# Attention rounds in whole units, and norms applied in smaller pieces, in a sandwich-norm layer

## The diff under test

In the attention heads, the uses of the two score slots stand in another order, so that the scores come in eight pairs, the sums are made in round 4 and the guard in round 10 in the second slot. The key-value unit is computed whole in the even rounds, the query parts are spread by a new list, and the scores of the next tile stand ahead of sums and guard. Of the guard's four matmuls two go; GpSimd adds the squares ahead of them instead. VectorE's and ScalarE's work is at other rounds. The weight casts of the layers are issued over 26 heads instead of 32, and the first two weight pieces load ahead of the end of the attention.

In the layers, x is added one piece of 512 columns a unit with its statistics right behind it, the sum is stored in quarters, and the second norm is applied in quarters in the block that follows. The output pieces of the first half stand in the units 3 to 7 of blocks 0 to 6 of stage 3. In the last block each row tile runs through both halves of the contraction at once and is normalized, added and stored while the next tile is computed.

```diff
-    USES = ["S0", "S1", "SUM"] + [f"S{r}" for r in range(2, 11)] + ["GUARD"] + [
-        f"S{r}" for r in range(11, 16)]
-    FIRST, SECOND = (0, 3, 5, 7, 9, 12, 14), (1, 4, 6, 8, 10, 13, 15)
-
-    QSTART = [0, 3, 5, 7, 10, 12, 15, 17, 19, 22, 24, 27, 29, 31, 34, 36, 36]
+    USES = [f"S{r}" for r in range(0, 6)] + ["SUM"] + \
+        [f"S{r}" for r in range(6, 12)] + ["GUARD"] + \
+        [f"S{r}" for r in range(12, 16)]
+
+    QROUNDS = [6, 1, 1, 4, 2, 1, 2, 1, 1, 5, 4, 1, 3, 2, 2, 0]
+    QSTART = [sum(QROUNDS[:r]) for r in range(KT + 1)]
     QCOL = [2 * ND, 2 * ND, 0, 0, ND, ND]
 
+    def slot(use):
+        return USES.index(use) % 2
+
     def slot_of(r):
-        return USES.index(f"S{r}") % 2
+        return slot(f"S{r}")
...
-        if r in SECOND:
+        if r % 2 == 1:
             t_nope(t, h, r, False).then_inc(s_sc, 1)
             return
         t_slot_free(t, h, f"S{r}")
         t_nope(t, h, r, True)
         t_rope(t, h, r, False).then_inc(s_sc, 1)
-        if r in FIRST:
-            t_slot_free(t, h, f"S{r + 1}")
-            t_rope(t, h, r + 1, True)
+        t_slot_free(t, h, f"S{r + 1}")
+        t_rope(t, h, r + 1, True)
...
-        g = SL[0]
-        t.matmul(g[:, 0:S // 8], ones128, sq_k, start=True, stop=False)
-        t.matmul(g[:, 0:S // 8], ones128, sq_kr, start=False, stop=True)
-        t.matmul(g[:, 512:512 + Q // 8], ones128, sq_q, start=True, stop=False)
-        t.matmul(g[:, 512:512 + Q // 8], ones128, sq_qr,
-                 start=False, stop=True).then_inc(s_gmm, 1)
+        g = SL[slot("GUARD")]
+        t.matmul(g[:, 0:S // 8], ones128, sq_k, start=True, stop=True)
+        t.matmul(g[:, 512:512 + Q // 8], ones128, sq_q,
+                 start=True, stop=True).then_inc(s_gmm, 1)
...
-                if r == 1 and h >= 1:
+                if r + 1 < KT:
+                    t_scores(t, h, r + 1)
+                elif h + 1 < NH:
+                    t_scores(t, h + 1, 0)
+                if r == 4 and h >= 1:
                     t_slot_free(t, h, "SUM")
                     t_sums(t, h - 1)
                 if r == 10 and h + 1 < NH:
                     t_guard(t, h + 1)
-                if r + 1 < KT:
-                    t_scores(t, h, r + 1)
-                elif h + 1 < NH:
-                    t_scores(t, h + 1, 0)
-                if h + 1 < NH:
+                if h + 1 < NH and r % 2 == 0:
                     t_kv_half(t, h + 1, r)
+                    t_kv_half(t, h + 1, r + 1)
...
-                if r == 1 and h >= 1:
-                    s_sum_log(s, h - 1)
                 if r + 1 < KT:
                     s_exps(s, h, r + 1)
                 elif h + 1 < NH:
                     s_exps(s, h + 1, 0)
-                if r % 2 == 1 and h + 1 < NH:
+                if r == 4 and h >= 1:
+                    s_sum_log(s, h - 1)
+                if r % 2 == 0 and h + 1 < NH:
                     s_kv_out(s, h + 1, r // 2)
-                if r == 1 and h >= 1:
+                if r == 10 and h >= 1:
...
-                if r in (4, 9, 14) and pn < NP:
-                    v_query_out(v, pn, 3 * (h % 2) + r // 5)
-                if r == 10 and h + 1 < NH:
+                if r in (1, 9, 14) and pn < NP:
+                    v_query_out(v, pn, 3 * (h % 2) + (1, 9, 14).index(r))
+                if r == 9 and h + 1 < NH:
                     v_guard(v, h + 1)
-                if r == 3 and h >= 1:
+                if r == 11 and h >= 1:
                     v_head_out(v, h - 1)
                 if r + 1 < KT:
                     v_add(v, h, r + 1)
-                if 11 <= r <= 14 and h % 2 == 0 and pn < NP:
-                    v_rope(v, pn, r - 11)
+                for part in range(4):
+                    if (9, 11, 16, 17)[part] == 16 * (h % 2) + r and pn < NP:
+                        v_rope(v, pn, part)
...
+        g.wait_ge(s_gch, 4 * h + 2)
+        g.tensor_tensor(out=sq_q, in0=sq_q, in1=sq_qr, op=ALU.add).then_inc(s_gch, 1)
         g.wait_ge(s_kve, 8 * h + 4)
-        g.wait_ge(s_gch, 2 * h + 2)
+        g.wait_ge(s_gch, 4 * h + 3)
         ks = k_nT[h % 2][:, 0:S:8]
-        g.tensor_tensor(out=sq_k, in0=ks, in1=ks, op=ALU.mult).then_inc(s_sqk, 1)
+        g.tensor_tensor(out=sq_k, in0=ks, in1=ks, op=ALU.mult).then_inc(s_gch, 1)
+        g.wait_ge(s_gch, 4 * h + 4)
+        g.wait_ge(s_sqkr, 2)
+        g.tensor_tensor(out=sq_k, in0=sq_k, in1=sq_kr, op=ALU.add).then_inc(s_sqk, 1)
...
+    CAST = [min(NH, h + h // 4) for h in range(NH + 1)]
...
-            g_cast_piece(g, h)
+            for piece in range(CAST[h], CAST[h + 1]):
+                g_cast_piece(g, piece)
...
+    def wplace(pc):
+        return (pc + 1) % 3
+
+    OUT_AT = {(m // 5, 3 + m % 5): m for m in range(32)}
...
+    def part_of(st, b, i):
+
+        return divmod(i, 4) if (st, b) != (3, NOB - 1) else (i % 2, i // 2)
...
-        kh, tt = divmod(i, 4)
+        kh, tt = part_of(st, b, i)
...
-                    if i == 2 and router_of(st, b):
+                    if i == 4 and router_of(st, b):
...
-    def s_ln2(s, g, tau):
+    def s_ln2(s, g, tau, w):
         idx = 4 * g + tau
-        s.wait_ge(s_nm, 5 * g + 2 + tau)
-        s.wait_ge(s_x1s[idx % 2], 16 * (idx // 2 + 1))
-        s.activation(out=zr[g][:, tau, :], in_=zr[g][:, tau, :], func=AF.Identity,
-                     scale=rsx[idx % 2], bias=nmx[idx % 2]).then_inc(s_a2, 1)
+        if w == 0:
+            s.wait_ge(s_nm, 5 * g + 2 + tau)
+        s.wait_ge(s_x1s[w], 16 * (idx + 1))
+        z = zr[g][:, tau, w * 1024:(w + 1) * 1024]
+        s.activation(out=z, in_=z, func=AF.Identity, scale=rsx[idx % 2],
+                     bias=nmx[idx % 2]).then_inc(s_a2, 1)
...
+    def s_last_norm(s, tau):
+        s.wait_ge(s_lmv, tau + 1)
+        s.activation(out=rs4[1][:, tau:tau + 1], in_=mv4[1][:, tau, 1:2], func=AF.Ln,
+                     bias=eps_col).then_inc(s_lll, 1)
+        s.wait_ge(s_lll, tau + 1)
+        s.activation(out=rs4[1][:, tau:tau + 1], in_=rs4[1][:, tau:tau + 1], func=AF.Exp,
+                     scale=-0.5).then_inc(s_lrs, 1)
+        s.wait_ge(s_lnm, tau + 1)
+        for c in range(4):
+            z = zr[1][:, tau, c * 1024:(c + 1) * 1024]
+            s.activation(out=z, in_=z, func=AF.Identity, scale=rs4[1][:, tau:tau + 1],
+                         bias=nm4[1][:, tau:tau + 1]).then_inc(s_la, 1)
...
+                    if st in (1, 2) and b % 2 == 1 and i == 0:
+                        s_rstd(s, 5 * g + 1 + tau, mvx[tau % 2][:, 1:2], rsx[tau % 2])
+                    if st in (1, 2) and b % 2 == 1 and i <= 3:
+                        s_ln2(s, g, tau, i)
                     if st in (1, 2) and b % 2 == 1 and 2 <= i <= 5:
                         s_wave_out(s, g, tau, i - 2)
-                    if st == 3 and i == 0:
-                        if b == 0:
-                            s_rstd(s, 10, mv4[0][:, :, 1], rs4[0])
-                            s.wait_ge(s_nm, 11)
-                        s_ln4(s, 0, tau, b % 2)
+                    if st == 3 and b == 0 and i == 2:
+                        s_rstd(s, 10, mv4[0][:, :, 1], rs4[0])
+                        s.wait_ge(s_nm, 11)
+                    if st == 3 and (b, i) in OUT_AT:
+                        m = OUT_AT[b, i]
+                        if m == 0:
+                            s_ln4(s, 0, 0, 0)
+                        if m % 4 == 1 and m < 28:
+                            s_ln4(s, 0, (m + 3) // 8, (m + 3) // 4 % 2)
...
+        m = 8 * idx + c
+        z = zr[g][:, tau, c * 512:(c + 1) * 512]
+        v.wait_ge(s_a3, idx + 1)
+        v.wait_ge(s_xp[m % 4], 16 * (m // 4 + 1))
+        v.tensor_tensor(out=z, in0=z, in1=XP[m % 4], op=ALU.add).then_inc(s_xa, 1)
+        v.wait_ge(s_xa, m + 1)
+        inst = v.bn_stats(out=stx[idx % 2][:, 6 * c:6 * c + 6], in_=z)
...
+    def v_last_norm(v, tau):
+        v.wait_ge(s_lst, tau + 1)
+        v.bn_aggr(out=mv4[1][:, tau, :], in_=stt[1][:, tau, :]).then_inc(s_lmv, 1)
+        v.wait_ge(s_lmv, tau + 1)
+        v.wait_ge(s_lrs, tau + 1)
+        v.scalar_tensor_tensor(out=nm4[1][:, tau:tau + 1], in0=mv4[1][:, tau, 0:1],
+                               scalar=-1.0, in1=rs4[1][:, tau:tau + 1], op0=ALU.mult,
+                               op1=ALU.mult).then_inc(s_lnm, 1)
+
+    def v_last_out(v, tau):
+        v.wait_ge(s_x1l[tau], 32)
+        for c in range(4):
+            j = 4 * tau + c
+            v.wait_ge(s_la, j + 1)
+            if j >= NOT:
+                v.wait_ge(s_td[j % NOT], 16 * (j // NOT))
+            elif j >= 6:
+                v.wait_ge(s_wd, 62)
+            v.tensor_tensor(out=OT[j % NOT], in0=zr[1][:, tau, c * 1024:(c + 1) * 1024],
+                            in1=x1r[:, tau, c * 1024:(c + 1) * 1024],
+                            op=ALU.add).then_inc(s_tc, 1)
+
+    def v_block_out(v, st, b, tt):
+        n = 32 * st + 4 * b + tt
+        z = zr[st % 2][:, tt, b * OBW:(b + 1) * OBW]
+        if st < 2:
+            v.wait_ge(s_cev, n + 1)
+        else:
```

(40 more changed lines are left out.)

## The computation

```python
def _layernorm(x, axis=-1, eps=1e-5):
    m = jnp.mean(x, axis=axis, keepdims=True)
    v = jnp.var(x, axis=axis, keepdims=True)
    return (x - m) / jnp.sqrt(v + eps)
# attention: H=4096, 32 heads, query rank 1536, key-value rank 512, rope 64, nope 128, value 128
q_c = rmsnorm(hidden_states @ w_qa, g_qa)
q = (q_c @ w_qb).reshape(b, s, NH, QK).transpose(0, 2, 1, 3)
kv = hidden_states @ w_kva
k_c, k_rope = (kv[..., :KVR], kv[..., KVR:])
k_c = rmsnorm(k_c, g_kva)
kst = (k_c @ w_kvb).reshape(b, s, NH, ND + VD).transpose(0, 2, 1, 3)
k_nope, v = (kst[..., :ND], kst[..., ND:])
...
scores = jnp.einsum('bhqd,bhkd->bhqk', query, key_s) * scaling
attn = jax.nn.softmax(scores, axis=-1)
out = jnp.einsum('bhqk,bhkd->bhqd', attn, v)
return out.transpose(0, 2, 1, 3).reshape(b, s, NH * VD) @ w_o
# feed-forward: router over 8 experts, top 2, rank-16 updates, base 4096 x 4096
combine = ...  # top-2 softmax weights, normalized
h = jnp.einsum('nd,erd->ner', xf, A_stack) * combine[..., None]
out = xf @ W_base.T + b_base + jnp.einsum('ner,eor->no', h, B_stack) * SCALING
# whole: x is (4, 2048, 4096), float32
x = x + _layernorm(attention(_layernorm(x)))
x = x + _layernorm(feed_forward(_layernorm(x)))
```

## The kernel as it stood

| What | Value |
|---|---|
| three timed runs, us | 2549.88, 2764.99, 2925.53 |
| profiled execution, its own time, us | 2539.62 |
| span of its slowest core, us | 2538.1 (cores 2529.9 to 2538.1) |
| TensorE matmul busy | 2377.0 us, 94% |
| VectorE, ScalarE, GpSimd busy | 53%, 41%, 10% |
| TensorE busy in the attention stretch 480 to 1470 us | 945.33 of 990 us |
| TensorE busy in the layers, 1570 to 2250 us | 675.8 of 680 us |
| wait of the matmuls for the first weight piece of the layers (out of wo_s) | 6.6 us |
| start of the last matmul in the chain that ended last, us | 2503.96 |
| mean granted TensorE clock of the slowest core | 0.984 |

### Its profile

How to read it: one execution, slowest core, us unless ns; L and a number is a source line. 1 busy time by engine, 2 the same in 40 slices (tenths; PEclk the granted TensorE clock), 3 DMA queues, 4 the chain that set the end, 5 groups by cost and what they waited for, 6 DMA issues and landing times.

```text
span 2538.1 us, 36515 instructions; the slowest of 8 cores (2529.9 to 2538.1 us)
## 1 busy us (share of the span) xinstructions
PE 2377.0 (94%) x12896; PEld 1077.7 (42%) x13154; DVE 1355.5 (53%) x1625; ACT 1043.2 (41%) x1133; POOL 244.8 (10%) x384
## 2 busy tenths in 40 slices
PE   5899998999999999999999997999999999999994
PEld 2344444444444444444444443444445444444442
DVE  7668645676777766777777674100233233432224
ACT  2452124666666666666666664000223221130002
POOL 2100000111110111111101110000000000101000
PEclk9899999999999999999999999999999999999997
DMA  9945622566557665765676449744655756667764
GB/s 152 170 77 92 95 34 40 78 90 78 76 78 93 87 76 78 94 74 77 80 94 85 56 59 177 185 156 143 216 182 190 213 178 203 197 209 237 217 197 166
DMA packets 53023, 322.29 MB, mean 127 GB/s; under 512 B 13936, under 2 KB 18032, under 8 KB 34928
## 3 DMA queue, kind: packets, MB, share of 16 engines
q0 software_dynamic: 40720, 176.28, 44.8%
q1 hardware_dynamic: 12128, 143.67, 17.7%
HBM read 429.07 MB, written 92.27 MB: 205 GB/s over the span
## 4 chain that ended last, share of the span: by engine, by line
PE 80%; DVE 7%; DMA 4%; issue 4%; ACT 2%; DVEq 0%; POOL 0%; ACTq 0%; POOLq 0%; SPq 0%
PE MB L1227 32%; PE Qb L816 9%; PE PC L842 7%; PE SL L754 7%; PE UP L322 7%; PE SL L763 5%; PE KVb L795 4%; PE KA L264 4%; PE KVb L802 4%; DMA xp<-xb 2%; ACT PT L910 2%; DMA wp<-wo_s 1%; DVE wtmp L445 1%; DMA wkva_b<-wkva 1%; DVE ropes L955 1%
## 5 line engine op out<-in xcount | busy, mean ns | idle before, releaser
L910 ACT ACTIVATE PT<-SL,negB 128x1024 bf16<-128x1024 f32 x512 | 570.3, 1115 | 358.4 <-PE SL L763 182.7
L1007 DVE TENSOR_TENSOR acc<-acc,PT 128x1024 f32<-128x1024 f32 x416 | 511.0, 1228 | 273.8 <-ACT PT L910 269.4
L1227 PE MATMUL MB<-wp,ln2T 128*128 128x512 bf16 x2002 | 452.9, 380 | 3.3 <-DVE ofh L1484 0.7
L1227 PE MATMUL MB<-wp,out_all 128*128 128x512 bf16 x2004 | 443.4, 380 | 8.8 <-DMA wp<-wo_s 6.6
L816 PE MATMUL Qb<-q_cT,wqb 128*128 128x512 bf16 x1120 | 319.1, 380 | 9.9 <-DVE ropes L955 7.3
L842 PE MATMUL PC<-PT,v 128*128 128x512 bf16 x1011 | 301.7, 379 | 13.3 <-DVE oc L1014 7.1
L754 PE MATMUL SL<-q_nT,k_nT 128*128 128x512 bf16 x962 | 291.1, 379 | 16.6 <-DVE negB L991 13.8
L1227 PEld LDWEIGHTS MB<-wp,out_all 128*128 128x128 bf16 x2048 | 199.8, 98 | 244.8 <-issue 9.2
L1227 PEld LDWEIGHTS MB<-wp,ln2T 128*128 128x128 bf16 x2048 | 199.6, 98 | 239.0 <-issue 4.9
L1487 DVE BATCH_NORM_STATS2 stt<-ofh 128x6 f32<-128x512 bf16 x128 | 88.8, 694 | 345.5 <-ACT ofh L1357 338.5
L1484 DVE TENSOR_TENSOR ofh<-MB,ex 128x512 bf16<-128x512 f32 x64 | 43.9, 686 | 248.4 <-PE MB L1238 248.4
(11 more groups left out here) (167 smaller groups left out, 1849.8 us busy)
## 6 DMA issues: line engine op xcount, KB each, us to landing
wp<-wo_s SPq DMA_DIRECT2D x32, 2048.0 KB, 10.3
wp<-wb_s SPq DMA_DIRECT2D x32, 2048.0 KB, 11.2
wo_s<-wo POOLq DMA_DIRECT2D x16, 2048.0 KB, 22.4
wb_s<-wbt POOLq DMA_DIRECT2D x16, 2048.0 KB, 22.5
wqb<-wqb POOLq DMA_DIRECT2D x16, 1152.0 KB, 15.7
xp<-xb POOLq DMA_DIRECT2D x64, 256.0 KB, 10.6
x_own<-xt POOLq DMA_DIRECT2D x24, 512.0 KB, 25.1
wqa<-wqa POOLq DMA_DIRECT2D x12, 1024.0 KB, 10.6
```

The source lines that it names most:

```text
L910: s.activation(out=PT[e % NPT], in_=SL[slot_of(r)][:], func=AF.Exp, bias=negB[h % 2], scale=CSCALE).then_inc(s_exp, 1)
L1007: v.tensor_tensor(out=acc_b if r == KT - 1 else acc_f, in0=acc_f, in1=PT[e % NPT], op=ALU.add).then_inc(s_add, 1)
L1227: inst = t.matmul(MB[tt][:], act, WP[pc % 3][:, k2, :], start=(k == 0), stop=(k == 31 and st < 2))
```

## A guess before measuring

Matmuls were taken to bound the kernel, TensorE being busy 94% of the span. Savings of 30 + 5 + 10 + 20 = 65 us from about 2548 gave 2483 us, range 2462 to 2520.

## On the chip

Change in run time: -3.6%.

The kernel after the change took 2447.34, 2449.04 and 2478.0 us, against 2542.08 and 2549.88 us before; the ratio is 0.9638, with a 95% interval of 0.9534 to 0.9742. Runs in which one die of the chip ran at a lower clock are left out of this. The profile after is the run of 2478.0 us. Its slowest core, core 2, began its first product with values at 443.5 us, with a granted clock of 0.82 in the first 300 us, and from there took as long as core 6, within 1 us. Core 6 (granted clock 0.991, first product at 409.8 us, span 2442.2 us) is read here, the core that is also read before (span 2538.1 us).

A forecast was written before the change was run, and what follows sets the result against it.

The forecast's parts named there:

- The heads: Attention heads: matmuls placed between producers and readers return about 30 of 42 us of waits; fewer guard matmuls give 5 us.
- The guard matmuls: Attention heads: two of four guard matmuls go, 0.16 us a head, 5 us for 32 heads.
- The layers: Layers: the 5.4 us wait for gated values goes, the 6.6 us wait for the first weight piece mostly: 10 us.
- The end: After the last matmul: normalizing each row tile in the last block cuts the 34 us tail to 14, gaining 20 us.
- The way to the other side: Heads: VectorE's late adds hold back exponentials 2.5 us a head, costing 77 us, ending near 2560; slower 0.05.

## Looking back

### Why the prediction was right in its direction and too small in size

**Outcome.** The forecast was 65 us less, 2483 us with a range from 2462. Core 6 became 95.9 us shorter, and two of the three timed runs took 2447.34 and 2449.04 us, below the range. The ratio is 0.9638 (0.9534 to 0.9742). The 30.9 us by which the sum was too small are 26.5 in the heads, 7.1 in the layers, 2.0 ahead of the heads, which no term foresaw, less 4.7 at the end.

**The heads: 35 us forecast (30 for waits, 5 for guard matmuls), 61.5 measured. This is the step that failed.** TensorE's waits in the heads stood in four rows of the profile before, 13.8 us for the guard value, 13.8 for ScalarE's copies out of the key-value bank, 7.3 for the query unit's rotary copy and 7.1 for the head's copy. The forecast expected 30 of these 42 us back, since each got matmuls between the producer and its reader. In fact all 42 us went but for 0.3, they were worth more than their rows say, and a term was missing, the fewer switches between kinds of matmul.

The main cause of the gain is that both chains that held the heads were loosened in one change. One was VectorE's queue (guard value, rotary copy, head copy); the other was ScalarE's copy out of the one key-value bank, behind an exponential. Two heads took 72.80 us before. With only the bank's chain loosened (the key-value unit computed whole) they took 73.0 us. With only VectorE's loosened (another order of the score slots, and another spread of the query parts) they took 72.73 to 73.3. With both loosened, and two guard matmuls a head fewer, they took 68.95. The slot order alone gave 72.36 and the query parts alone 74.7. The last step, from 72.73 to 68.95, also holds GpSimd's additions for the guard and the earlier weight casts. Neither was tried alone, but by the starts of the matmuls 3.3 of its 3.78 us stood between the scores and the filling of the bank, which is the bank's chain, and 0.33 in the guard matmuls. With VectorE's four rotary products put back at their old places in the kernel after, two heads took 70.15 us: that chain alone brings 1.2 us back.

So the saving is not a sum of waits, each with its own share. Removing the 13.8 us of waits for the bank brought TensorE earlier to VectorE's copies and made it wait there: 7.1 us for the head copy became 18.0.

**The price of a wait was taken from the idle rows, and these are too low.** A matmul of 512 columns is recorded with 379 ns, but the next starts 216 ns after it (sixteen take 3.45 us). A pause of 0.16 us is thus hidden under the matmul before it, and in these traces pauses up to 0.28 us stood in no row. In a pair of heads before, five pauses came to 3.3 us by the starts of the matmuls, and to 2.45 us by the rows. In the kernel with slot order and query parts changed together the rows gave 1.0 us where the pair was 3.8 us too long. By the starts, the 3.85 us a pair are 3.1 us of pauses (3.35 before, 0.24 after), 0.33 of guard matmuls, and about 0.4 of two switches fewer to matmuls of 64 rows (0.1 us in and 0.1 us out for each). Over sixteen pairs that is 50 us of pauses, where 30 were forecast, and 6 us of switches, where nothing was.

The Trainium skill, "TensorE: Matmul & The Clock Gate", section "Back-to-back issue gap", gives N/2.4 + 2.5 ns for the gap of an isolated matmul at full clock, about 216 ns for 512 columns, and 131 ns for a sustained stream. Here the sustained stream of the layers itself ran at 216 ns (sixteen matmuls in 3.45 us), so the trace agrees with the formula and not with the 131 ns. The Trainium skill, "TensorE: Matmul & The Clock Gate", section "Single matmul latency", gives (398 + N)/2.4 ns at full clock, which is 379 ns for 512 columns; the records here have that length. The Trainium skill, "Perfetto Trace Analysis", says at its head that matmul busy time is a bad metric of how close a kernel is to its limit, since matmuls are pipelined; here 1.6 of the 3.9 us that a pair lost were "busy".

**The guard matmuls: 5 us forecast.** 0.33 us a pair by their starts, 5 us for 32 heads: as forecast.

**The layers: 10 us forecast, 17.1 measured.** The waits were read rightly: 5.4 us for the gated values and 6.6 us for the first weight piece are both gone, all of the 12 us and not 10. What each also cost was left out, the low clock behind it. In the 6 us after the wait for the gated values the granted clock was 0.61, and sixteen matmuls after the wait for the first piece took 4.98 us instead of 3.45. These are rows of the kernel before:

```profile
2284.00:2290.00 6.00, 5.72 (x17) 2.30 (x19) 1.73 (x4) 3.02 (x2) 1.63 (x3) 0.61 0.98 368
...
1565.00:1571.00 6.00, 5.63 (x20) 2.25 (x21) 0.00 (x0) 0.00 (x0) 0.00 (x0) 0.71 0.97 224
```

Such a figure is a mean over two levels: in both stretches the matmuls first start 427 ns apart (1.2 GHz), nine of them in the upper row and seven in the lower, and then 216 ns apart (2.4 GHz). With the attention part alone, the wait for the first piece is gone and that for the gated values (5.1 us) still there; the four stages took 936.5 us, and with both gone 928.0. So that one wait stood for 8.5 us at most, 5.1 of wait and 2.7 of matmuls at the lower clock among them. The low clock does not follow on every core: on core 5 of that run the same wait was 2.8 us, the granted clock behind it was 1.00 and the stages took 931.1 us, but on core 2 a wait of 2.4 us was followed by 0.72 over 6 us.

**The end: 20 us forecast, 15.3 measured.** The forecast put 14 us behind the last matmul, for one row tile that stays; 19.0 us were measured. The mechanism was right, and the term missed a lag. That tile itself takes 13.0 us, from its first addition at 2429.15 us to the end at 2442.2. But VectorE and ScalarE take 8.9 us from one of the last four tiles to the next, and TensorE 7.12. They fall behind, and take up the last tile 6 us after the start of the matmul that ended it.

**The way to the other side.** It was feared that VectorE, which now waits up to 5.7 us at a head's beginning for the query unit, would be late with its adds and hold back the exponentials. It does wait so, and then runs up to eight adds without a pause (11.07 us), while the exponentials it needs lie ready in their six buffers. ScalarE waits for VectorE's adds 2.6 us a pair (3.8 before), and TensorE does not see it. With the new spread of the query parts alone, however, VectorE's lateness did reach TensorE, through the guard value (35.7 us of waits), and the kernel took 2577.75 us: the danger was real, and the other parts of the change take it away.

### What to carry to other kernels

Where TensorE waits in small pauses for two engines, test whether one chain alone holds the period: if removing one engine's waits makes another's grow, price the change by the period with all of them gone (the matmuls' own pitch and their switches, summed), not by the idle rows. Measure pauses by the starts of matmuls, with count times pitch taken off. When the last tiles' norms move into the last block, compare the chain per tile of the other engines with TensorE's time per tile, since the difference piles up behind the last matmul.

### What the runs showed of the hardware that was not expected

- A pause of up to 0.28 us between matmuls of 512 columns showed as no wait (0.71 us from the start of one pair of matmuls to the next, of which 0.43 is pitch).
- A switch from matmuls of 128 rows to matmuls of 64 rows and back cost 0.19 us (0.31 us from start to start on either side, instead of 0.22); sixteen of them stand in a pair of heads after the change.
- A wait of 5.4 to 6.6 us of TensorE was followed by a granted clock of 0.61 to 0.71 over 6 us; after the one of 6.6 us sixteen matmuls took 1.5 us longer. With waits under 3 us both happened: a clock of 1.00 behind 2.8 us on one core, of 0.72 behind 2.4 us on another.
- One core ran its first 300 us at a granted clock of 0.82, with matmuls of 512 columns starting 262 ns apart, and the next 960 us of heads at 1.00.
- The first weight piece, 2 MB, took 32.41 us where it was loaded beside the last two weight casts (issued 13 us ahead of it), against a median of 10.3 us. With the casts issued earlier, or with the piece loaded earlier, no wait was left.
